# Two LayerNorms of a woven schedule, each split into a statistics step and a scaling step

## What was changed

`layernorm` is cut into `variance` (statistics and variance) and `normalized` (wait for the root, then scale). `middle` and `end` have a step more: the two parts stand in successive steps of VectorE, and TensorE's and GpSimd's threads get an empty step in the same place. JOIN goes from 4 to 5 and END from 3 to 4. So `braid` lays the steps of `middle` in the 11 slots of a count pass at 0, 2, 4, 6, 8 where they were at 0, 2, 5, 8, and those of `end` (with two of `feed` behind) in a tally pass at 0, 1, 3, 5 and 6, 8 where they were at 0, 2, 4 and 6, 8. The norm of the feed-forward block still calls both parts in one step.

```diff
-        def layernorm(dve, st, w, dst, src, n, flag=None):
+        def variance(dve, st, w, src):
 
             moments(dve, st, w, src)
             st.post(dve.tensor_scalar(w.var[:], w.mv[:, :, 1], 1.0, LN_EPS, ALU.mult, ALU.add), w.var_ready)
+            st.settle()
+
+        def normalized(dve, st, w, dst, src, n, flag=None):
+
             dve.wait_ge(w.rstd_ready, n)
             for t in range(TT):
                 st.post(dve.tensor_scalar(dst[t], src[t], w.mv[:, t, 0:1], w.rstd[:, t:t + 1],
                                           ALU.subtract, ALU.mult), flag)
+
+        def layernorm(dve, st, w, dst, src, n, flag=None):
+
+            variance(dve, st, w, src)
+            normalized(dve, st, w, dst, src, n, flag)
...
-        OPEN, JOIN, TURN, END = 5, 4, 4, 3
+        OPEN, JOIN, TURN, END = 5, 5, 4, 4
...
             bj.fill(summed(pe, bj.claim(pe), X1s[i % 2], YT, k3(w1("outw"), 2)), "dve")
             yield
+            yield
             pe.wait_ge(S("x2_ready"), TT * (i + 1))
...
             bank = bj.take(dve, "dve")
-            layernorm(dve, st, norm_a, token_tiles(X2r[i % 2]), tiles(bank), i + 1, S("x2_ready"))
+            variance(dve, st, norm_a, tiles(bank))
+            yield
+            normalized(dve, st, norm_a, token_tiles(X2r[i % 2]), tiles(bank), i + 1, S("x2_ready"))
             st.settle()
...
             yield from idle(2)
             root_pool(pool, norm_a, i + 1)
+            yield
             yield
             yield
...
             ba.fill(summed(pe, ba.claim(pe), X2r[i % 2], ZT, k3(w1("yout"), 2)), "dve")
             yield
+            yield
...
             bank = ba.take(dve, "dve")
-            layernorm(dve, st, norm_e, token_tiles(Zb[i % 2]), tiles(bank), i + 1, S("z_ready"))
+            variance(dve, st, norm_e, tiles(bank))
+            yield
+            normalized(dve, st, norm_e, token_tiles(Zb[i % 2]), tiles(bank), i + 1, S("z_ready"))
             st.settle()
...
             yield from idle(2)
             root_pool(pool, norm_e, i + 1)
+            yield
             yield
```

## The computation

```python
def _layernorm(x, axis=-1, eps=1e-05):
    m = jnp.mean(x, axis=axis, keepdims=True)
    v = jnp.var(x, axis=axis, keepdims=True)
    return (x - m) / jnp.sqrt(v + eps)
...
    x = _layernorm(x + _L1_attn_ref(...), axis=-1)        # 16 heads, causal, with a memory term
    x = _layernorm(x + _L1_xattn_ref(x, ctx, itok, ...), axis=-1)   # 16 heads over 64 gathered keys per query
    x = _layernorm(x + _L1_ffn_ref(x, ...), axis=-1)      # router, 8 low-rank experts, two branches
```

## Where the time went without the edit

| | us |
|---|---|
| median of 3 runs | 2574.84 |
| lowest, highest | 2568.9, 2577.97 |
| the profiled execution | 2571.01 |
| its span | 2569.2 |
| TensorE busy | 2203.8 (86%) |
| VectorE busy | 1340.0 (52%) |
| ScalarE busy | 995.6 (39%) |

### Its profile

How to read it: one execution, slowest core, us unless ns; L and a number is a source line. 1 busy time by engine, 2 the same in 40 slices (tenths; PEclk the granted TensorE clock), 3 DMA queues, 4 the chain that set the end, 5 groups by cost and what they waited for, 6 DMA issues and landing times. The chain is left out here.

```text
span 2569.2 us, 38948 instructions
## 1 busy us (share of the span) xinstructions
PE 2203.8 (86%) x13569; PEld 1547.9 (60%) x13637; DVE 1340.0 (52%) x3927; ACT 995.6 (39%) x3145; POOL 362.7 (14%) x639
## 2 busy tenths in 40 slices
PE   8588888889999987897727789899999999999887
PEld 4266665656777764676514456566666666766654
DVE  7245556464635454321149457565656565666441
ACT  3133535445454534352212245444434344444320
POOL 2044252332504142001000000000000000000000
PEclk9767989888899978997859699999999999999988
DMA  8000000001233111445550000000000000000000
GB/s 305 9 5 1 5 5 10 9 9 32 97 103 106 44 38 51 154 175 194 166 168 0 15 10 5 6 5 10 5 5 10 5 10 5 6 5 5 5 1 9
DMA packets 50763, 116.27 MB, mean 45 GB/s; under 512 B 8192, under 2 KB 30464, under 8 KB 46976
## 3 DMA queue, kind: packets, MB, share of 16 engines
q1 hardware_dynamic: 49024, 109.49, 12.6%
q0 software_dynamic: 1536, 4.20, 0.5%
HBM read 90.20 MB, written 23.46 MB: 44 GB/s over the span
## 5 line engine op out<-in xcount | busy, mean ns | idle before, releaser
L690 ACT ACTIVATE PRS<-PT 128x384 f32<-128x384 f32 (+1 forms) x512 | 266.1, 520 | 653.7 <-PE PT L621 653.5
L755 DVE TENSOR_REDUCE negmax<-SM 128x2 f32<-128x512 f32 x432 | 283.5, 685 | 194.3 <-PE SM L584 96.7
L621 PE MATMUL PT<-const_sb,PRS 128*128 128x128 f32 x1664 | 309.6, 304 | 51.7 <-ACT PRS L690 49.5
L705 ACT ACTIVATE PRS<-SM,negmax 128x128 f32<-128x128 f32 x608 | 248.1, 420 | 184.8 <-DVE negmax L755 184.8
L621 PEld LDWEIGHTS PT<-const_sb,PRS 128*128 128x128 f32 x1664 | 206.1, 153 | 147.6 <-issue 97.6
L2758 DVE TENSOR_SCALAR arena<-arena 128x256 bf16<-128x256 bf16 x1024 | 210.3, 279 | 9.9 <-PE SC L2776 9.0
L574 PE MATMUL SM<-haloU,QM 32*128 32x128 f32 (+1 forms) x1056 | 172.9, 376 | 7.1 <-ACT PRS L705 4.7
L574 PEld LDWEIGHTS SM<-haloU,QM 32*128 32x128 f32 x1056 | 131.2, 216 | 22.8 <-ACT PRS L705 8.6
L2776 PE MATMUL SC<-arena,identb 128*128 128x256 bf16 x1024 | 138.2, 278 | 2.4 <-DVE arena L2758 2.4
L636 PE MATMUL OA<-PRS,big 128*32 128x256 f32 (+1 forms) x1024 | 133.7, 387 | 3.0 <-ACT PRS L690 3.0
L574 PE MATMUL SC<-haloU,QM 32*128 32x128 f32 (+1 forms) x480 | 111.3, 388 | 28.3 <-ACT PRS L705 28.3
(11 more groups left out here) (565 smaller groups left out, 4072.3 us busy)
## 6 DMA issues: line engine op xcount, KB each, us to landing
arena<-lay SPq DMA_DIRECT2D x50, 1024.0 KB, 4.9
arena<-lay SPq DMA_DIRECT2D x1, 7700.5 KB, 21.4
rows<-OT SPq DMA_DIRECT2D x2, 3456.0 KB, 32.4
arena<-lay SPq DMA_DIRECT2D x1, 3862.0 KB, 20.6
arena<-rows SPq DMA_DIRECT2D x25, 128.0 KB, 2.6
arena<-lay SPq DMA_DIRECT2D x25, 128.0 KB, 5.1
rows<-arena SPq DMA_DIRECT2D x25, 128.0 KB, 4.4
rows<-OT SPq DMA_DIRECT2D x1, 2432.0 KB, 21.3
```

The lines of the kernel that those rows point to most:

```text
L621: ins = pe.transpose(bank[:, o:o + P], PR[n % 4][:, t, k * P:(k + 1) * P], ident)
L690: act.activation(dst, src, ACT.Copy).then_inc(S("probs_moved"), 1)
L705: ins = act.activation(dst, src, ACT.Exp, bias=negmax[:, h, r:r + 1], accum_out=rsum[:, t, h:h + 1])
L755: st.post(dve.tensor_reduce(negmax[:, ORDER[s], :], two(banks[s % NB]), AX.X, ALU.max, negate=True), S("max_ready"))
```

## Forecast, written ahead of the run

TensorE was taken to bound layer 1, with VectorE mattering only where it makes a softmax late. Closing norms 6 us plus other norms 1 to 2 us: about 8 us off 2574.84, so 2567 us, range 2555 to 2581.

## Measured

New time over old: 0.9923, so faster.

| kernel | runs | median us | ratio to before, 95% interval |
|---|---|---|---|
| before, beside it | 9 | 2574.51 (2563.73 to 2586.62) | |
| changed | 9 | 2556.09 (2538.21 to 2570.59) | 0.9923 [0.9894, 0.9952] |

The account below looks back on a forecast made before the run.

Parts of the forecast that it names:

- the mechanism: Closing norm's VectorE slot: removing 0.80 us of idling and 0.99 us of scaling starts the row maximum about 1.8 us earlier.
- the wait behind the closing norm: TensorE's 0.81 us idle for exponentials: more than covered by the earlier row maximum, but some stays as the slot thins.
- its total of 14.1 us: All TensorE waits of scores for exponentials in the profile before: 14.1 us in 14 times.
- All eight were priced at 0.8 us: Closing norms, split between variance and scaling: 0.8 us gained at each of eight, 6 us.
- 6 forecast: Gain counted for the eight closing norms together: 6 us, at 0.8 us each.
- the drain: Serial end of the kernel: said to keep its length.
- The failed step: Sum of the gains at closing norms, 6 us, and other norms, 1 to 2 us: about 8 us off 2574.84.
- The forecast of 8 us: Whole kernel: about 8 us off 2574.84, giving 2567 us.
- their term: Norms of the other attention, in matmul-bound passes: eight give 1 to 2 us together.
- The feared other side: New step counts thin the next slot: one new 0.81 us wait in each of 16 norms, 13 us, 2588 us; slower 0.17.

## Looking back

### Why the prediction was right in direction and too small

**Main cause.** The gain comes from the split of the closing norm, the one behind the gathered attention. With that norm alone split, the kernel took 2556.64 us against 2576.99 before (ratio 0.9928 [0.9904, 0.9953]), the size of the whole change (2556.09 against 2574.51, 0.9923 [0.9894, 0.9952]). With only the norm behind the causal attention split, it took 2570.12 us (0.9979 [0.9955, 1.0004]), no clear difference. With both split but every other step left at its old slot, it took 2552.92 against 2568.58 (0.9942). Moving the steps without splitting took 2574.67 against 2568.58 (1.002). So in the measured time it is the splitting, not the moving, and nearly all in one of two norms. At an equal granted clock some 6 of the 18 us remain (6.0 in the traces), where waits of TensorE went away; the rest goes with a higher granted clock, and why the clock is higher is open.

**The direction was right, and the mechanism exists.** It was said that VectorE, held by the norm for 0.80 us of idling and 0.99 us of scaling, makes the next row maximum, and by it the exponentials and TensorE's next scores, late. With the steps left in place and the norm split, just that wait of 0.81 us disappeared from the passes of the causal attention (tally passes), and such a pass at the same granted clock of 0.95 took 65.63 us where it had taken 66.50.

**How the actual change got there was not foreseen, and that the price fits is in part luck.** It was said that the wait behind the closing norm would mostly go, with a remainder because the sum moves one slot forward. In the changed kernel that wait is 0.97 us, not less than 0.81: in the thin slot TensorE arrives earlier too. The split does work there, for with the same places and whole norms the waits at this point are 1.36 and 1.28 us, 2.64 together; but it only makes good what the moved sum costs. What shrank against the kernel before is another wait, which the forecast had only within its total of 14.1 us: 1.29 us at slot 1, down to 0.23, because the step counts also moved a scaling matmul of 1.13 us there. With that matmul moved alone and nothing split, the same wait fell to 0.23 us. A steady tally pass at a clock of 0.95 takes 65.89 us where it took 66.50: 0.6 us, and 0.5 over the five steady ones at equal clock, where 0.8 was said.

**Not all closing norms are alike.** All eight were priced at 0.8 us, but in the trace before only the five in steady tally passes have the 0.81 us wait behind them. To compare at equal clock within traces, the length of a stretch is multiplied by its mean granted clock. So taken, the five passes gave 2.6 us together and the first tally pass that is woven with a gathered attention 1.5 us. In the stretch with no tally pass the norm delayed something else: the wait of the next matmul for a bank that VectorE had not yet drained fell from 3.14 to 0.88 us. This stretch, with the last pass of the gathered attention, went from 87.21 to 81.70 us; 2.1 us of that stand at equal clock, and the rest is a clock of 0.96 where it had been 0.92. The three together are 6.2 us, with 6 forecast. The last closing norm lies in the drain, which took 96.42 us where it had taken 96.67.

**The failed step is the sum: it priced waits at an unchanged clock.** The forecast of 8 us counted only idle time of TensorE. At equal clock the changed kernel is about that much faster: by 5.5 or 8.3 us, against the two sets of runs of the kernel before whose clock is known, each give or take 3; and by 6.0 us in the traces, from the end of the first pass of the gathered attention to the end of the last. "At equal clock" for whole runs means by the slope of all runs here, 2.34 us of span per 0.001 of mean granted clock. The term that the sum lacks is the granted clock: its mean was 0.8931 in the changed kernel and 0.8891 and 0.8879 in the kernel before, which that slope values at 9.4 and 12.1 us. With both norms split in place, on one and the same chip, 17.5 us between the mean spans divide into 12.6 that go with a clock higher by 0.0054 and 4.9 at equal clock. How a clock lengthens a pass is seen in one pass of the gathered attention: 66.56 us at 0.974 before, 64.96 us at 1.00 with the norms split in place, with the same 398 matmul rows.

The Trainium skill, "TensorE: Matmul & The Clock Gate", in its Terms, prices time at the lower clock at its duration times one minus the ratio of the clocks. By that rule, as an estimate, a span of 2560 us gains 2.56 us per 0.001 of mean clock; the runs here gave 2.34, so they agree with it fairly well. For the pass just named the rule gives an estimate of 1.7 us (0.026 of 66.56), and the trace has 1.60.

**The passes of the gathered attention (count passes) were rightly called bound by matmuls, but their term was too large.** It was 1 to 2 us for eight norms together. A pass of 66.56 us at a clock of 0.97 takes 66.54 us after the change, although VectorE no longer idles 0.80 us in it, and the six that lie before the drain are no shorter at equal clock. With that norm alone split no gain at equal clock is shown.

**The feared other side did not come**, a slot left too thin to cover the softmax, with 2588 us. But its mechanism exists: with sum and scaling step moved and the norms left whole, the thin slot behind the sum waits 1.36 and 1.28 us, and the kernel is 6 us slower in the medians.

**What stays open** is why the clock rises. Fewer waits are not the whole answer: the kernel with the moved steps and whole norms, which waits longer, had 0.8909 where before on the same chip had 0.8891, and the one with only the other norm split had 0.8923 against 0.8879 and kept both waits of the tally passes. With the scaling step alone moved, one wait of 1.06 us less per pass, five tally passes gained 0.8 us each at equal clock, as much as by the split; but the mean clock stayed (0.8882), and so did the time (0.9991). Nor does most of the clock's spread lie where the norms are: over the eight traces, TensorE stood at half speed for 406 to 478 us before the end of the first tally pass, where all kernels run the same instructions, and for 96 to 123 us after it. With both norms split in place it was 65 us less than before the change, 41 of them in that first stretch. That the part of the gain that goes with the clock is caused by the removed waits is therefore not shown. It was not tried how the placing of the steps, apart from the waits, acts on the clock.

### What to carry to other kernels

Where one engine serves a pipelined main pass and side work in one queue, cut the side work at the point where it waits for a third engine, and put the rest behind the next urgent instruction of the main pass; look first at the side step that stands ahead of the engine's most urgent work, since the same cut gave all of the gain in one place and nothing clear in the other. Cutting adds a step and may shift its neighbours: list the slots before and after, and price what moves out of or into slots where the main engine already waits. With TensorE near 95% busy, record the granted clock of every run and compare at equal clock: here a clock higher by 0.004 went with 9 us, more than the change in the waits gave.

### What the runs showed of the hardware

One and the same program, the kernel before, ran 35 times on one chip with spans from 2550 to 2585 us and mean clocks from 0.881 to 0.895; for the most part the one follows the other. Within one execution, tally passes of equal work take 66.5 to 68.0 us at 0.95 and 0.92 before the change, and 62.45 to 65.63 us at 1.00 to 0.95 with the norms split in place.

A gain in idle time can be missing from a stretch's length within one trace. From the end of the third tally pass to the end of the eighth (ten passes, five of each kind), before:

```profile
1659.43:2329.41 669.98, 638.07 (x3936) 446.25 (x3972) 400.02 (x1431) 288.95 (x816) 10.34 (x15) 0.96 0.02 7
```

and after:

```profile
1659.35:2329.51 670.16, 643.84 (x3941) 447.65 (x3972) 401.00 (x1431) 289.50 (x816) 10.40 (x15) 0.96 0.02 7
```

Idle time falls from 31.9 to 26.3 us, busy time rises by 5.8, and the stretch is as long as before. To four digits the clocks are 0.9606 and 0.9567, and length times clock is 643.6 and 641.1 us. So the stretch is 2.4 us shorter at equal clock, and the lower clock takes that back; the other 3 us or so of idle time that turned into busy time are not the clock.

For idle time is not to be compared between traces to a microsecond. A count pass shows 398, 399 or 404 matmul rows, with 2.68, 2.35 and 1.55 us of idle time (before, changed, closing norm split alone, all at 0.97), and its length times clock is 64.85, 64.83 and 64.83 us.
